# Value products with four column tiles, expert outputs at the end of a pair, and both masks ahead of the second sums

## The chip, the cores and the metric

One Trainium2 chip; the program runs on all 8 of its cores, each with its own four of the 32 sequences and with nothing sent between cores. The metric is the device time of the slowest core, in microseconds (us). Engines are called TensorE (PE, its weight loads PEld), VectorE (DVE), ScalarE (ACT), GpSimd (POOL) and SyncE (SP, which issues the DMAs of the loop).

## The reference

One pre-norm transformer layer in float32, for 32 sequences of 256 rows and 128 channels:

```python
x = x + attention(layernorm(x))     # 16 heads of 8 channels
x = x + experts(layernorm(x))       # 8 experts, the best 2 of each row
# attention, pe_k[q,k] = rel_k[clip(k - q, -64, 64) + 64], pe_v alike:
score = einsum('bhqd,bhkd->bhqk', q, k) + einsum('bhqd,qkd->bhqk', q, pe_k)
attn  = softmax(score)
ctx   = einsum('bhqk,bhkd->bhqd', attn, v) + einsum('bhqk,qkd->bhqd', attn, pe_v)
```

The change touches the last product, attn with pe_v, and the order in which expert outputs stand in the loop. Each expert computes silu(x w0) * (x w1), then a product with wo ("output"), which is scaled by the row's weight and added to the residual.

## The kernel before, in words

A core has 4 sequences (NB), each cut in two chunks of 128 queries. A chunk is a **unit** w of 8 slots (SL), and a slot works on two heads. The loop of every engine goes over **pairs** of slots (0, 2, 4, ...; a pair is named here by its even slot), and each engine has its own written-out order within a pair; semaphores alone join them. Unit w has slots 8w to 8w+7, but what follows from its softmax lies later: its value products stood after slots 8w+8 and 8w+10, its context after slot 8w+12.

TensorE's pair (lines 774 to 803): scores of both slots and position logits of slots six later; `hidden` for the first half of an expert; the first `transposes`; `output` of the expert before; `hidden` for the second half; the second `transposes`; then value products or the context where one is due. Between them stand steps of `chain(hs)`, which the tables PRE and POST place by slot and half slot: projections of the next sequence, and the output projection, second norm and gate of the last. In pairs 2 to 26 there are no experts yet, and four matmuls on zeros (`keep_busy`) stand ahead of the second transposes. Experts run from slot 28; slot 62 holds the last scores, and a tail of experts follows.

ScalarE's pair: copy the odd slot's logits, copy the first transposes (pT, L858), two exponentials (L843), the tanh of the expert (L865), copy the second transposes, two exponentials; after a context, a copy of it (L871). VectorE's pair: the row sums with the bias of the first slot (`head_logits`, L999), then the mask of the value products if there is one (`own_rows`, mown, L1010), the copy of the even slot's logits (L987), the second slot's sums, steps of the chain, the add of the expert's output (L1098), silu (L1080) and the gated product (L1086). SyncE stores the logits and loads them back skewed as the bias, two pairs ahead of their use. The loop of GpSimd does small steps of the chain.

**Value products** (L602): pe_v differs for every query, so for each group of 8 queries one matmul has a band of pe_v (128 keys by 64 columns, 8 queries of 8 channels) as weights and the 16 heads' probabilities of those 8 queries (128 columns) as moving data. Only the block of a query with itself is wanted, so VectorE multiplies all with a mask (`own`), and the context sums the blocks. 64 weight columns fill half of the array, so two groups share it as column tiles. One unit has 24 products, as one band reaches one or both key chunks; in the profile each is two weight loads and two matmuls (float32). Half of the queries fill the bank GX; then the mask empties it, and the second half follows in the next pair.

**Banks.** GX serves value products, context, outputs and some stacks; LX serves the chain. `gx_taken`, `lx_taken` hold the semaphores that free a bank, and `free` waits for them ahead of the next writer. An output in GX is freed by its two adds on VectorE (s_add). Transposes and the odd slot's logits share the bank PT, so the next pair's scores and logits wait until ScalarE has copied the second transposes.

Of the kernel before, what the change touches and what calls it, by code (L numbers as in the profile page):

```python
# [23 lines left out]
P = 128  # L24
B_ALL, S, D = 32, 256, 128
NB = B_ALL // CORES
H, HD = 16, 8
R = 64
NC = S // P
SL = 8  # L30
NU = NB * NC
NS = SL * NU
# [12 lines left out]

PRE = {"SUMS": (-16, 0), "NORM": (-14, 0), "ROWS_T": (-12, 0), "PROJECT": (-11, 0), "HI_LO": (-10, 0),
       "STACK0": (-8, 0), "STACK1": (-8, 0), "STACK2": (-6, 0), "STACK3": (-4, 0), "VALUES": (-9, 0)}
POST = {"CX0": (14, 0), "CX1": (22, 0), "CN_T": (23, 0), "OUT_PROJ": (24, 1), "NORM2": (25, 1), "XS": (26, 1),
        "GATE": (27, 0), "GATE_SUM": (28, 0), "WEIGHTS": (28, 1)}
EV_AT = (9, 11)  # L50
CTX_AT = (13, 13)

W_SLOT = (4, 6)
SPLIT_SLOT = (8, 10)
# [26 lines left out]
WO_SLOT_OF = {j: SLOT_OF[2 * j] + (4 if j >= J_TAIL else 2) for j in range(NJ)}  # L81
WO_AT = {}
# [4 lines left out]

def output_bank(j):

    if j >= J_TAIL:  # L90
        return 2 * (j % 2)
    return 0


def heads_of(n):
# [4 lines left out]
def ev_terms(c, t):  # L100

    if c == 0:
        return [(0, 15 - t)] + ([(1, 31 - t)] if t >= 8 else [])
    return ([(0, 7 - t)] if t < 8 else []) + [(1, 23 - t)]


NEV = 24
SMALL = (("ident", P), ("bqk", 2), ("ek_ref", NC), ("mask", 2), ("iota", NE), ("gate", NE),
         ("bv", D), ("ev_rows", HD), ("edge", 2 * D), ("bout", D), ("w_out", D))
SMALL_AT = {}  # L110
# [6 lines left out]
def layer_program(nc, x, w_qkv, small, sel_in, ek_win, pick_in, w0, w1, wo, out):  # L117
    ctx = ExitStack()
    with ctx:
        def sb(name, shape, dt=F32):  # L120
            return ctx.enter_context(nc.sbuf_tensor(name, shape, dt))
# [11 lines left out]
        edge = edge_f.rearrange("p (e d) -> p e d", e=2)  # L133
        wqkv_sb = sb("wqkv_sb", [P, 3 * D])
        ek_sign = sb("ek_sign", [P, 1])
        eighth = sb("eighth", [P, 2, 8])
        own = sb("own", [P, 2, 8])
        rsel = sb("rsel", [P, VS])
        sel = sb("sel", [P, 4, P], F32R)
        w01_hi = sb("w01_hi", [P, 2, NE, HID], F32R)  # L140
        w01_lo = sb("w01_lo", [P, 2, NE, HID], F32R)
        wo_sb = sb("wo_sb", [P, NE, NM, D])
        ek = sb("ek", [P, NC, WIN], F32R)
        evt = sb("evt", [P, NC, NEV, 64])
        mhalf = sb("mhalf", [P, NC])
        bout_far = sb("bout_far", [P, NC, D])

# [18 lines left out]
        pT = sb("pT", [P, 2, NC, H, P])  # L166
        mown = sb("mown", [P, 8, H, 16])
# [22 lines left out]
        ev_raw = late[:, 0:2048]  # L190
# [87 lines left out]
            {place(POST, k, b): b for b in range(NB)} for k in ("CN_T", "OUT_PROJ", "NORM2", "XS", "GATE",  # L278
                                                                "GATE_SUM", "WEIGHTS"))
        CX = {place(POST, f"CX{c}", b): (b, c) for b in range(NB) for c in range(NC)}  # L280
        EV, CTX = {}, {}
        for w in range(NU):
            for i in range(2):
                EV.setdefault(SL * w + EV_AT[i], []).append((w, i))
                CTX.setdefault(SL * w + CTX_AT[i], []).append((w, i))
        DONE = {WO_SLOT_OF[NE * b + NE - 1] + 1: b for b in range(NB)}

# [70 lines left out]
        def _(gp_):  # L358
# [35 lines left out]

            def value_rows(c):

                first = 8 * (1 - c)
                gp_.tensor_tensor(evt[:, c, :, :].rearrange("p n (q d) -> p (n q) d", d=HD),
                                  ev_raw[:, 64 * first:64 * (first + NEV)].rearrange("p (n d) -> p n d", d=HD),
                                  edge[:, 1 - c, 0:HD].unsqueeze(1).to_broadcast([P, 8 * NEV, HD]),  # L400
                                  ALU.subtract).then_inc(s_evt, 1)

            def own_queries():

                gp_.wait_ge(s_eighth, 1)
                for i in range(8):
                    gp_.tensor_copy(own[:, :, i:i + 1], eighth[:, :, 7 - i:8 - i]).then_inc(s_own, 1)

            def split(i, quarter):
                w_hi, w_lo = (w[:, i, :, :].rearrange("p n h -> p (n h)") for w in (w01_hi, w01_lo))  # L410
# [16 lines left out]
            for slot in range(SLOTS):  # L427
# [19 lines left out]
                for i in range(2):  # L447
                    k = (slot - SPLIT_SLOT[i]) // 4
# [4 lines left out]
        def _(pe):  # L453
# [145 lines left out]
                                  ident)  # L599
                last.then_inc(s_pt_ps, 1)  # L600

            def value_products(w, half):  # L602

                c = w % NC
                free(gx_taken)
                pe.wait_ge(s_pt, SL * (w + 1))
                if w < 2:
                    pe.wait_ge(s_evt, w + 1)
                for a in range(4):
                    terms = [ev_terms(c, 2 * (4 * half + a) + par) for par in range(2)]  # L610
                    for k in range(len(terms[0])):
                        for par in range(2):
                            t = 2 * (4 * half + a) + par
                            kc, at = terms[par][k]
                            last = mm(GX[64 * par:64 * par + 64, P * a:P * a + P], evt[:, c, at, :],  # L615
                                      pT[:, w % 2, kc, :, 8 * t:8 * t + 8], start=(k == 0),
                                      stop=(k == len(terms[0]) - 1))
                last.then_inc(s_ev_ps, 1)
                gx_taken.append((s_m, 2 * w + half + 1))

            def context(w, part):
                b = w // NC
# [40 lines left out]
            def output(j):  # L663
                b, e = divmod(j, NE)
                k = output_bank(j)
                taken = (gx_taken, lx_taken, rb_taken)[k]
                free(taken)
                pe.wait_ge(s_ug, j + 1)
                if j == 0:
                    pe.wait_ge(s_wo_in, 64)  # L670
                for c in range(NC):
                    for m in range(NM):
                        last = mm(OUTB[k][:, D * c:D * c + D], act_of[j % RING][:, S * m + P * c:S * m + P * c + P],  # L673
                                  wo_sb[:, e, m, :], start=(m == 0), stop=(m == NM - 1))
                last.then_inc(s_wo, 1)
                taken.append((s_add, 2 * j + 2))
# [97 lines left out]
            for slot in range(0, SLOTS, 2):  # L774
                fill = FILL.get(slot, (0, 0, 0))
                keep_busy(fill[0], H0)
                scores_and_logits(slot)
                if 2 * slot in STACK:
                    stacks(STACK[2 * slot])
                for h in HALVES.get(slot, []):  # L780
                    hidden(*divmod(h, 2))
                if slot == CONST_SLOT:
                    far_rows()
                chain(2 * slot)
                keep_busy(fill[1], H0)
                if 2 <= slot < NS + 2:
                    transposes(slot - 2)
                if slot == CONST_SLOT:
                    far_out()
                chain(2 * slot + 1)  # L790
                for j in WO_AT.get(slot, []):
                    output(j)
                for h in HALVES.get(slot + 1, []):
                    hidden(*divmod(h, 2))
                chain(2 * slot + 2)
                keep_busy(fill[2], H0)
                if 2 <= slot < NS + 2:
                    transposes(slot - 1)
                chain(2 * slot + 3)
                for half in EV.get(slot + 1, []):  # L800
                    value_products(*half)
                for part in CTX.get(slot + 1, []):
                    context(*part)

# [132 lines left out]
        def _(dve):  # L937
# [64 lines left out]
                                           accum_out=nmax[:, s % 2, i:i + 1]).then_inc(s_ttr, 1)  # L1002

            def own_rows(w, half):
                dve.wait_ge(s_ev_ps, 2 * w + half + 1)
                if w >= 1:
                    dve.wait_ge(s_pv, w)
                else:
                    dve.wait_ge(s_own, 8)
                V.tensor_tensor(mown[:, 4 * half:4 * half + 4, :, :].rearrange("p a h (e q) -> p (a h) e q", e=2),  # L1010
                                GX[:, :].rearrange("p (k q) -> p k q", q=8).unsqueeze(2).to_broadcast([P, 64, 2, 8]),
                                own[:, :, :].unsqueeze(1).to_broadcast([P, 64, 2, 8]),
                                ALU.mult).then_inc(s_m, 1)

            def context_rows(b, c):
# [140 lines left out]
            for slot in range(0, SLOTS, 2):  # L1156
                if slot < NS:
                    head_logits(slot)
                for half in EV.get(slot - 1, []):
                    own_rows(*half)  # L1160
                if slot + LEAD < NS:
                    take_logits(slot + LEAD)
                for b, g in STACK.get(2 * slot, []):
                    if g % 2 == 1:
                        take_stack(b, g, (GX, LX)[g // 2])
                if slot < NS:
                    head_logits(slot + 1)
                chain(2 * slot)
                if slot == CONST_SLOT:
                    dve.wait_ge(s_far_ps, 2)  # L1170
                    V.tensor_tensor(bout_far[:, :, :], LX[:, 0:NC * D].rearrange("p (c d) -> p c d", c=NC),
                                    bout_sb.unsqueeze(1).to_broadcast([P, NC, D]), ALU.add).then_inc(s_bout, 1)
                chain(2 * slot + 1)
                for j in WO_AT.get(slot, []):
                    add_expert(j)
                for h in HALVES.get(slot, []):
                    silu(h // 2)
                chain(2 * slot + 2)
                for h in HALVES.get(slot + 1, []):
                    gated(h // 2)  # L1180
                chain(2 * slot + 3)
# [66 lines left out]
```

## Time and profile before

| what | value |
|---|---|
| median of 3 runs | 270.6 us (270.37 to 270.92) |
| the profiled execution | 273.03 us |
| its span, slowest core (core 1) | 271.2 us |
| spans of the 8 cores | 267.2 to 271.2 us |
| TensorE busy (matmuls) | 225.6 us, 83% of the span |
| VectorE busy | 181.5 us, 67% |
| ScalarE busy | 139.4 us, 51% |
| TensorE's granted clock, mean of the core | 0.942 to 0.966 of 2.4 GHz |

The span runs from the first to the last instruction of core 1; 1.8 us of the profiled execution lie around it. A matmul's record is longer than the time it takes from the next one, since matmuls are pipelined; the chain of waits shows what each piece adds.

### The profile page before, as it was taken

To read this page: it belongs to the slowest core of one execution; us is meant where nothing else is said; L and a number is where in the kernel's file an instruction comes from. 1 tells how busy PE (TensorE), PEld (TensorE's weight loads), DVE (VectorE), ACT (ScalarE), POOL (GpSimd) and SP (SyncE) were. 2 spreads that over 40 slices of the span, in tenths; PEclk is the share of its full clock that TensorE was granted. 3 is DMA by queue.
4 is the path that set the end of the run, shared out by engine and by line. 5 is a ranking of instruction groups with operands and counts; after the bars stand their busy time and mean duration, and the time that the engine had idled before them with its cause. 6 is when DMAs were issued, how large, how long until landed. Compare 5 with 4: busy or idle time off the path is not lost.

```text
span 271.2 us, 6881 instructions; the slowest of 8 cores (267.2 to 271.2 us)
## 1 busy us (share of the span) xinstructions
PE 225.6 (83%) x2565; PEld 189.2 (70%) x2565; DVE 181.5 (67%) x599; ACT 139.4 (51%) x299; POOL 44.0 (16%) x64
## 2 busy tenths in 40 slices
PE   5671787898896799879978979899889898989994
PEld 1340554675574578868968868778878787889994
DVE  2541875466655739969666895776787655587984
ACT  1230679568566736757465654755755562133220
POOL 7032522423724110011101100000011000011000
PEclk9575599999999979999988999999999999999999
DMA  5957869898887764644445444646561000000000
GB/s 142 241 157 188 198 171 206 226 216 216 242 214 205 163 148 99 150 118 120 117 116 116 98 103 117 144 98 138 144 142 41 22 0 4 2 0 4 19 0 22
DMA packets 43697, 32.98 MB, mean 122 GB/s; under 512 B 1936, under 2 KB 43280, under 8 KB 43536
## 3 DMA queue, kind: packets, MB, share of 16 engines
q1 hardware_dynamic: 43232, 32.01, 48.5%
q10 hardware_dynamic: 432, 0.53, 0.9%
q8 instruction: 21, 0.34, 0.6%
q14 instruction: 12, 0.10, 0.2%
HBM read 18.38 MB, written 14.17 MB: 120 GB/s over the span
## 4 chain that ended last, share of the span: by engine, by line
PE 63%; DVE 15%; issue 7%; DMA 7%; ACT 7%; SPq 0%; DVEq 0%; ACTq 0%
PE gx_b L615 9%; PE pt_b L598 7%; PE gx_b L673 7%; PE gx_b L632 6%; PE h_b L658 4%; DMA bias<-lscr 4%; DVE mown L1010 4%; PE sa_b L547 4%; PE h_b L659 3%; PE h_b L660 3%; DVE sneg L999 3%; PE gx_b L635 3%; ACT pT L858 2%; PE rb_b L673 2%; PE h_b L680 2%
## 5 line engine op out<-in xcount | busy, mean ns | idle before, releaser
L843 ACT ACTIVATE prob<-sneg,nmax 128x256 f32<-128x256 f32 x128 | 57.6, 500 | 8.2 <-DVE nmax L999 8.2
L858 ACT ACTIVATE pT<-pt_b 128x512 f32<-128x512 f32 x64 | 38.2, 597 | 43.0 <-PE pt_b L598 42.7
L999 DVE CUSTOM_DVE_ANT_0 sneg<-sa_b,bias 128x256 f32<-128x256 f32 x64 | 24.6, 422 | 50.1 <-PE sa_b L547 37.1
L598 PE MATMUL pt_b<-small_sb,prob 128*128 128x128 f32 x256 | 41.0, 285 | 1.7 <-ACT pT L858 1.6
L598 PEld LDWEIGHTS pt_b<-small_sb,prob 128*128 128x128 f32 x256 | 30.5, 146 | 7.7 <-issue 5.8
L658 PE MATMUL h_b<-xw_hi,w_hi 128*128 128x256 f32 x104 | 34.0, 327 | 0.6 <-DVE ffn L1080 0.6
L615 PE MATMUL gx_b<-pT,evt 128*64 128x128 f32 x384 | 25.4, 283 | 8.2 <-ACT pT L858 4.7
L673 PE MATMUL gx_b<-wo_sb,ffn 128*128 128x128 f32 x200 | 27.5, 281 | 4.0 <-DVE mown L1010 4.0
L615 PEld LDWEIGHTS gx_b<-pT,evt 128*64 128x64 f32 x384 | 21.8, 141 | 11.6 <-issue 7.7
L660 PE MATMUL h_b<-xw_hi,w_lo 128*128 128x256 f32 x104 | 29.5, 284 | 0.0
L659 PE MATMUL h_b<-xw_lo,w_hi 128*128 128x256 f32 x104 | 29.5, 284 | 0.0
L673 PEld LDWEIGHTS gx_b<-wo_sb,ffn 128*128 128x128 f32 x200 | 24.5, 193 | 6.1 <-DVE mown L1010 6.0
L547 PE MATMUL sa_b<-qk 32*128 32x256 f32 x64 | 16.6, 341 | 11.4 <-DVE nmax L999 7.2
L999 DVE CUSTOM_DVE_ANT_0 sneg<-sb_b,bias 128x256 f32<-128x256 f32 x64 | 24.3, 418 | 0.0
L658 PEld LDWEIGHTS h_b<-xw_hi,w_hi 128*128 128x128 f32 x104 | 19.9, 191 | 3.6 <-DVE ffn L1080 0.9
L547 PEld LDWEIGHTS sa_b<-qk 32*128 32x128 f32 x64 | 10.0, 194 | 17.6 <-issue 10.1
L632 PE MATMUL gx_b<-pT,val 128*32 128x128 f32 x512 | 20.0, 274 | 2.2 <-DVE resid L1098 2.2
L865 ACT ACTIVATE ffn<-h_b 128x512 f32<-128x512 f32 x26 | 15.3, 587 | 12.5 <-PE h_b L660 12.5
L1010 DVE TENSOR_TENSOR mown<-gx_b,own 128x1024 f32<-128x1024 f32 x16 | 19.5, 1220 | 2.0 <-PE gx_b L615 2.0
L659 PEld LDWEIGHTS h_b<-xw_lo,w_hi 128*128 128x128 f32 x104 | 20.0, 192 | 0.0
L660 PEld LDWEIGHTS h_b<-xw_hi,w_lo 128*128 128x128 f32 x104 | 19.9, 191 | 0.0
L1098 DVE SCALAR_TENSOR_TENSOR resid<-gx_b,wf,resid 128x128 f32<-128x128 f32 x50 | 15.1, 343 | 6.6 <-PE gx_b L673 6.1
(157 smaller groups left out, 469.7 us busy)
## 6 DMA issues: line engine op xcount, KB each, us to landing
lscr<-lrow SPq DMA_DIRECT2D x32, 384.0 KB, 4.4
bias<-lscr SPq DMA_DIRECT2D x32, 384.0 KB, 6.0
lscr<-pT SPq DMA_DIRECT2D x4, 256.0 KB, 7.0
pT<-vscr SPq DMA_DIRECT2D x1, 1024.0 KB, 8.2
ffn<-w SPq DMA_DIRECT2D x4, 256.0 KB, 7.3
wo_sb<-w SPq DMA_DIRECT2D x4, 256.0 KB, 7.7
wo_sb<-wo SPq DMA_DIRECT2D x4, 256.0 KB, 7.0
resid<-x SPq DMA_DIRECT2D x4, 128.0 KB, 6.9
```

What stands on the lines that cost most here:

```text
L547: return mm(SCORE[s % 2][:, S * i:S * i + S], qk[rows, b % 2, g, 0, P * c:P * c + P], qk[rows, b % 2, g, 1, :], start=True, stop=True)
L598: last = tr(PT[:, S * kc + P * i:S * kc + P * i + P], prob[:, s % 4, i, P * kc:P * kc + P], ident)
L615: last = mm(GX[64 * par:64 * par + 64, P * a:P * a + P], evt[:, c, at, :], pT[:, w % 2, kc, :, 8 * t:8 * t + 8], start=(k == 0), stop=(k = ...
L632: mm(GX[32 * m:32 * m + 32, P * g:P * g + P], val[:, b % 2, kc, 4 * g + m, :], pT[:, w % 2, kc, 4 * g + m, :], start=(kc == 0), stop=False)
L658: mm(o_m, w01_hi[:, i, e, cols], xw_hi[:, b % 2, :], start=True, stop=False)
L659: mm(o_m, w01_hi[:, i, e, cols], xw_lo[:, b % 2, :], start=False, stop=False)
L660: last = mm(o_m, w01_lo[:, i, e, cols], xw_hi[:, b % 2, :], start=False, stop=True)
L673: last = mm(OUTB[k][:, D * c:D * c + D], act_of[j % RING][:, S * m + P * c:S * m + P * c + P], wo_sb[:, e, m, :], start=(m == 0), stop=(m ...
L843: f(prob[:, s % 4, i, :], sneg[:, s % 2, i, :], ACT.Exp, bias=nmax[:, s % 2, i:i + 1], scale=-1.0).then_inc(s_exp, 1)
L858: f(pT[:, w % 2, :, h0:h0 + 5:4, :], PT[:, :].rearrange("p (c h q) -> p c h q", c=NC, h=2), ACT.Copy).then_inc(s_pt, 1)
L999: V.tensor_tensor_reduce(out=sneg[:, s % 2, i, :], in0=SCORE[s % 2][:, S * i:S * i + S], in1=bias[:, q % 4, 2 * (s % 2) + i, col:col + S], ...
L1010: V.tensor_tensor(mown[:, 4 * half:4 * half + 4, :, :].rearrange("p a h (e q) -> p (a h) e q", e=2), GX[:, :].rearrange("p (k q) -> p k q" ...
```

## The change

Three things change. Value products take four queries each: weights of 32 columns, 64 moving columns, four column tiles, 48 products for a unit in place of 24, all in one pair (both halves fill GX at once: 8 groups of 64 columns), and both masks follow one another in the next pair, ahead of the even slot's logits and the second slot's sums. The context comes one pair earlier, in the pair of the masks. In pairs that hold neither value products nor a context, an expert's output goes to the end of the pair, behind the second transposes, and its add into the next pair of VectorE, behind the first sums. In the pair with the masks the output goes to LX in place of GX. CN_T and GATE of the chain move by half a slot, behind the second transposes.

```diff
-POST = {"CX0": (14, 0), "CX1": (22, 0), "CN_T": (23, 0), "OUT_PROJ": (24, 1), "NORM2": (25, 1), "XS": (26, 1),
-        "GATE": (27, 0), "GATE_SUM": (28, 0), "WEIGHTS": (28, 1)}
-EV_AT = (9, 11)
-CTX_AT = (13, 13)
+POST = {"CX0": (14, 0), "CX1": (22, 0), "CN_T": (23, 1), "OUT_PROJ": (24, 1), "NORM2": (25, 1), "XS": (26, 1),
+        "GATE": (27, 1), "GATE_SUM": (28, 0), "WEIGHTS": (28, 1)}
+EV_AT = 9
+CTX_AT = (11,11)
...
 def output_bank(j):
     if j >= J_TAIL:
         return 2 * (j % 2)
-    return 0
+    return 1 if WO_SLOT_OF[j] % SL == (EV_AT + 1) % SL else 0
+
+def output_last(s):
+    return s < NS and s % SL not in ((EV_AT - 1) % SL, (CTX_AT[0] - 1) % SL)
...
     if c == 0:
-        return [(0, 15 - t)] + ([(1, 31 - t)] if t >= 8 else [])
-    return ([(0, 7 - t)] if t < 8 else []) + [(1, 23 - t)]
-NEV = 24
+        return [(0, 31 - t)] + ([(1, 63 - t)] if t >= 16 else [])
+    return ([(0, 15 - t)] if t < 16 else []) + [(1, 47 - t)]
+NEV = 48
...
-        eighth = sb("eighth", [P, 2, 8])
-        own = sb("own", [P, 2, 8])
+        eighth = sb("eighth", [P, 4, 4])
+        own = sb("own", [P, 4, 4])
-        evt = sb("evt", [P, NC, NEV, 64])
+        evt = sb("evt", [P, NC, NEV, 32])
...
-            def value_products(w, half):
+            def value_products(w):
                 c = w % NC
                 free(gx_taken)
                 pe.wait_ge(s_pt, SL * (w + 1))
                 if w < 2:
                     pe.wait_ge(s_evt, w + 1)
-                for a in range(4):
-                    terms = [ev_terms(c, 2 * (4 * half + a) + par) for par in range(2)]
+                for a in range(8):
+                    terms = [ev_terms(c, 4 * a + m) for m in range(4)]
                     for k in range(len(terms[0])):
-                        for par in range(2):
-                            t = 2 * (4 * half + a) + par
-                            kc, at = terms[par][k]
-                            last = mm(GX[64 * par:64 * par + 64, P * a:P * a + P], evt[:, c, at, :],
-                                      pT[:, w % 2, kc, :, 8 * t:8 * t + 8], start=(k == 0),
+                        for m in range(4):
+                            t = 4 * a + m
+                            kc, at = terms[m][k]
+                            last = mm(GX[32 * m:32 * m + 32, 64 * a:64 * a + 64], evt[:, c, at, :],
+                                      pT[:, w % 2, kc, :, 4 * t:4 * t + 4], start=(k == 0),
                                       stop=(k == len(terms[0]) - 1))
                 last.then_inc(s_ev_ps, 1)
-                gx_taken.append((s_m, 2 * w + half + 1))
+                gx_taken.append((s_m, 2 * w + 2))
...
                 chain(2 * slot + 1)
-                for j in WO_AT.get(slot, []):
-                    output(j)
+                if not output_last(slot):
+                    for j in WO_AT.get(slot, []):
+                        output(j)
                 for h in HALVES.get(slot + 1, []):
                     hidden(*divmod(h, 2))
...
                 chain(2 * slot + 3)
-                for half in EV.get(slot + 1, []):
-                    value_products(*half)
+                if output_last(slot):
+                    for j in WO_AT.get(slot, []):
+                        output(j)
+                if slot + 1 in EV:
+                    value_products(EV[slot + 1])
                 for part in CTX.get(slot + 1, []):
                     context(*part)
...
             for slot in range(0, SLOTS, 2):
                 if slot < NS:
                     head_logits(slot)
-                for half in EV.get(slot - 1, []):
-                    own_rows(*half)
+                if output_last(slot - 2):
+                    for j in WO_AT.get(slot - 2, []):
+                        add_expert(j)
+                if slot - 1 in EV:
+                    own_rows(EV[slot - 1], 0)
+                    own_rows(EV[slot - 1], 1)
                 if slot + LEAD < NS:
                     take_logits(slot + LEAD)
...
                 chain(2 * slot + 1)
-                for j in WO_AT.get(slot, []):
-                    add_expert(j)
+                if not output_last(slot):
+                    for j in WO_AT.get(slot, []):
+                        add_expert(j)
```

The rest of the diff follows from four queries in place of eight: `own_rows` waits for one count of s_ev_ps for a unit and reads columns 256 half to 256 half + 255 of GX as 64 blocks of 4, with the same 1,024 products on each partition; `own_queries` makes 4 copies in place of 8; `value_rows` makes the same number of elements.

## Rows read from the trace of the kernel before

**Rows 1.** Busy time of each engine over the span, the page of core 1.

```profile
PE 225.6 (83%) x2565; PEld 189.2 (70%) x2565; DVE 181.5 (67%) x599; ACT 139.4 (51%) x299; POOL 44.0 (16%) x64
```

**Rows 2.** Windows, core 1: three early units, four units, tail (length, busy, clock).

```profile
42.57:112.32 69.75, 58.64 (x765) 45.24 (x764) 43.02 (x163) 45.98 (x102) 19.70 (x24) 0.98 0.79 193
112.32:140.00 27.68, 24.14 (x304) 21.43 (x305) 20.67 (x66) 16.78 (x37) 2.92 (x4) 1.00 0.52 125
140.00:169.98 29.98, 26.42 (x318) 23.88 (x319) 22.68 (x82) 17.25 (x39) 1.65 (x3) 0.94 0.44 103
169.98:195.15 25.17, 22.41 (x294) 20.01 (x295) 18.40 (x57) 15.85 (x35) 0.00 (x0) 1.00 0.55 128
195.15:216.50 21.35, 18.90 (x254) 16.86 (x254) 16.81 (x64) 11.69 (x27) 1.65 (x3) 1.00 0.33 79
216.50:236.25 19.75, 17.92 (x244) 16.27 (x240) 11.43 (x26) 6.75 (x13) 0.00 (x0) 1.00 0.01 2
```

**Rows 3.** Windows of core 1: pairs 48, 50, 52 and 54, one each.

```profile
169.98:176.57 6.59, 5.81 (x68) 5.29 (x68) 4.43 (x14) 4.37 (x10) 0.00 (x0) 1.00 0.66 153
176.57:182.34 5.77, 5.17 (x55) 4.41 (x54) 4.95 (x14) 3.29 (x8) 0.00 (x0) 1.00 0.37 98
182.34:189.83 7.49, 6.89 (x134) 6.11 (x133) 4.95 (x14) 4.23 (x10) 0.00 (x0) 1.00 0.64 130
189.83:195.15 5.32, 4.54 (x46) 4.20 (x43) 4.07 (x15) 3.95 (x9) 0.00 (x0) 1.00 0.49 127
```

**Rows 4.** Chain of waits, pairs 48 to 52 (start, us added, what).

```profile
171.39 0.46 PE pt_b L598 x4
171.85 0.89 PE gx_b L673 x8
...
173.46 0.45 PE pt_b L598 x4
173.94 0.61 ACT pT L858
...
174.68 1.97 PE gx_b L615 x32
...
177.89 1.15 DVE mown L1010
179.08 1.16 PE gx_b L673 x8
...
181.38 1.02 PE gx_b L615 x16
...
187.14 0.57 PE gx_b L632 x16
...
187.94 0.44 PE gx_b L632 x16
```

**Rows 5.** Timeline of ScalarE in pair 48 (start, us, what, idle before).

```profile
171.89 0.60 ACT L858 ACTIVATE pT<-pt_b 128x512 f32<-128x512 f32 x1 [0.81 <-PE pt_b L598]
172.38 0.90 ACT L843 ACTIVATE prob<-sneg,nmax 128x256 f32<-128x256 f32 x2
173.19 0.58 ACT L865 ACTIVATE ffn<-h_b 128x512 f32<-128x512 f32 x1
```

**Rows 6.** TensorE, line 632, window 130.28 to 130.345 (first 0.05 us of a context).

```profile
L632 PEld LDWEIGHTS gx_b<-pT,val x8: 106/108/109, 130.3 to 130.3; 128*32 128x32 f32 x8
L632 PE MATMUL gx_b<-pT,val x4: 297/297/297, 130.3 to 130.3; 128*32 128x128 f32 x4
```

**Rows 7.** Timeline of ScalarE in pair 42, core 1.

```profile
152.32 0.38 ACT L899 ACTIVATE xs<-lx_b 128x256 f32<-128x256 f32 x1
```

**Rows 8.** DMA issues, of the page: bias loads, us to landing.

```profile
bias<-lscr SPq DMA_DIRECT2D x32, 384.0 KB, 6.0
```

**Rows 9.** Window of pair 26 on core 1 (clock 0.80).

```profile
92.14:100.82 8.68, 7.36 (x65) 5.69 (x63) 4.09 (x19) 4.42 (x10) 0.72 (x1) 0.80 0.67 155
```

**Rows 10.** Window of pair 26 on core 2 (clock 1.00).

```profile
89.61:96.67 7.06, 5.68 (x64) 4.37 (x64) 4.10 (x19) 4.42 (x10) 0.72 (x1) 1.00 0.58 154
```

More of the change, by code:

```diff
@@ L280, in layer_program @@
         CX = {place(POST, f"CX{c}", b): (b, c) for b in range(NB) for c in range(NC)}
-        EV, CTX = {}, {}
+        EV = {SL * w + EV_AT: w for w in range(NU)}
+        CTX = {}
         for w in range(NU):
             for i in range(2):
-                EV.setdefault(SL * w + EV_AT[i], []).append((w, i))
                 CTX.setdefault(SL * w + CTX_AT[i], []).append((w, i))
@@ L395, in value_rows @@
             def value_rows(c):
-                first = 8 * (1 - c)
+                first = 16 * (1 - c)
                 gp_.tensor_tensor(evt[:, c, :, :].rearrange("p n (q d) -> p (n q) d", d=HD),
-                                  ev_raw[:, 64 * first:64 * (first + NEV)].rearrange("p (n d) -> p n d", d=HD),
-                                  edge[:, 1 - c, 0:HD].unsqueeze(1).to_broadcast([P, 8 * NEV, HD]),
+                                  ev_raw[:, 32 * first:32 * (first + NEV)].rearrange("p (n d) -> p n d", d=HD),
+                                  edge[:, 1 - c, 0:HD].unsqueeze(1).to_broadcast([P, 4 * NEV, HD]),
                                   ALU.subtract).then_inc(s_evt, 1)
@@ L405, in own_queries @@
                 gp_.wait_ge(s_eighth, 1)
-                for i in range(8):
-                    gp_.tensor_copy(own[:, :, i:i + 1], eighth[:, :, 7 - i:8 - i]).then_inc(s_own, 1)
+                for i in range(4):
+                    gp_.tensor_copy(own[:, :, i:i + 1], eighth[:, :, 3 - i:4 - i]).then_inc(s_own, 1)
             def split(i, quarter):
@@ L1004, in own_rows @@
             def own_rows(w, half):
-                dve.wait_ge(s_ev_ps, 2 * w + half + 1)
+                dve.wait_ge(s_ev_ps, w + 1)
                 if w >= 1:
@@ L1008, in own_rows @@
                 else:
[L1009 to L1012, printed above, removed]
+                    dve.wait_ge(s_own, 4)
+                V.tensor_tensor(mown[:, 4 * half:4 * half + 4, :, :].rearrange("p a h (e q) -> p (a h) e q", e=4),
+                                GX[:, S * half:S * half + S].rearrange("p (k q) -> p k q", q=4).unsqueeze(2)
+                                .to_broadcast([P, 64, 4, 4]),
+                                own[:, :, :].unsqueeze(1).to_broadcast([P, 64, 4, 4]),
                                 ALU.mult).then_inc(s_m, 1)
```

## The prediction, made before the kernel ran

> **What bounds the kernel now.** I read the page first: TensorE 225.6 us of 271.2, VectorE 181.5, ScalarE 139.4 [rows 1]. A reader could take it for a kernel bound by TensorE alone, but a matmul's record overlaps the next, so I went on to the windows. In unit w=5 (pairs 48 to 54, 25.17 us, clock 1.00 throughout) each pair is longer than TensorE's busy time by 0.6 to 0.8 us [rows 3]. The chain says where that lies. In pair 48 the second transposes end at 173.91, ScalarE copies them from 173.94, and the value products start at 174.68: 0.74 us from the copy's start, in which TensorE waits [rows 4]. A pair that ends in transposes (54 here) has the same wait ahead of its next scores. In pair 50 the mask (1.15 us in the chain) holds GX, so the expert's output ends 3.67 us after the pair's start (179.08 + 1.16 - 176.57), where pair 48's ends at 2.76 (171.85 + 0.89 - 169.98): 0.91 us of wait, and pair 52 has it again [rows 3, 4]. So the stage with experts is bound by TensorE's order of work plus two kinds of wait, on ScalarE's copy and on the mask. About 1.8 us of the profiled execution (273.0) lie around its span; the median of the runs, 270.6, is 2.4 under it. I size terms on the span and take the sum off the median.
>
> **Value products.** A unit has one group of 16 records (8 products) and one of 32. In the chain they add 1.02 and, up to the next pair's start, 1.89 us (176.57 - 174.68) [rows 3, 4]. The difference, 0.87, is 16 records or 8 couples of column tiles: 0.109 us for a couple, and a fixed 0.15 at the start. With four tiles the context's L632 adds 0.44 for 16 records, so again 0.11 for a round, but of four [rows 4]. A round of 128 moving columns takes 0.109 whether two or four tiles share it, so I read the columns as the price and halve it for 64. After: 96 matmul records are 24 rounds of 0.0545, 1.31, plus 0.15, 1.46 us. Before 2.91. Gain 1.45 a unit, **11.6 us** for 8 units. Bounds: no gain by columns (24 rounds at 0.109 and 0.15, 2.77) leaves 1.1 us in all; loads that aren't hidden are a rival below. I take the value near the low end, since two and four tiles give the same round: what is issued doesn't set it. Twelve instructions of that kind started within 0.065 us [rows 6].
>
> That is where a rule speaks against the change. The Trainium skill, page "TensorE: Matmul & The Clock Gate", section "Wait — 56ns, not 53.3ns?", states that the time from start to start never drops below about 25 ns however small the matmul is. By it 96 records would take an estimated 2.4 us and the gain would shrink to about 3 us in all. In this trace eight loads and four matmuls share 65 ns, so it doesn't hold between different column tiles in a burst; whether it holds for the mean no row shows.
>
> **The order, in a plain unit**, replayed pair by pair with these durations (w=5).
> - First pair (48): the output now finds GX held by the output of the pair before, whose add stands behind the first sums on VectorE: 0.18 us late. Then 4.88 to the value products and 1.46: 6.35, and 7.0 where VectorE comes late from the pair before, as after pair 46 (below).
> - Second pair (50): the output in LX doesn't wait (0.91 gone), no second half (1.02 gone), the context comes in (189.83 - 187.14, 2.7): 6.6. The new wait is the context's for both masks. They start 1.3 after the pair's start (177.89 - 176.57) and take 1.15 each, done at 3.6 [rows 3, 4]; TensorE arrives at 3.8. So it costs nothing here, but the cover is the output and two hidden halves. What queues behind the second mask on VectorE (logit copy, second sums, add, silu, gate) goes back 1.15, and ends 6.7 after the start, ahead of the next pair's sums at 7.1.
> - Third pair (52): context and wait gone, the output behind the transposes. TensorE alone would need 4.0. ScalarE's order now decides: copy 1.91 after the pair's start, two exponentials from 2.40, tanh from 3.21 and 0.5 for it, so the second copy at 3.7 (171.89, 172.38, 173.19 less 169.98 [rows 3, 5]), and scores 0.74 later: 4.5 in place of 7.49. So of the 0.74 that the output is to fill, only some 0.3 is won.
> - Fourth pair (54): 5.05 in place of 5.32, for the same reason.
>
> Sum 23.15 against 25.17 [rows 3]: 2.0 won, 1.45 of it the value products. The mask's waits (1.8) are won too and mostly given back: later adds, ScalarE, VectorE.
>
> **The other units**, replayed alike; these are estimates from the same durations.
> - w=3, 27.68 before [rows 2]: 24.85. Pair 36 is 3.4 shorter without its context; pair 38 gains nothing, as CN_T waits for the value copy on VectorE as before.
> - w=4, 29.98 [rows 2], with 1.6 us of lower clock that I leave in both: 29.7. Two new waits eat what pair 44 gains (4.3). In pair 40 two stacks stand at the start and use GX, held by the output of pair 38 until VectorE has added it behind the sums: 1.4, with what follows 1.9. In pair 42 XS and the output now both use LX: the output waits until ScalarE has copied XS, at 152.32 to 152.70, some 4.5 after the pair's start, because that copy stands behind exponentials and tanh [rows 7]; then GATE waits for the output's add. 2.4 more for the pair.
> - w=6 without its last pair, 21.35 [rows 2]: 19.7. Pair 58 has the LX wait again (+2.15), pair 60 loses context, mask and the gate's wait (-4.3).
> - Last pair and tail, 19.75 [rows 2]: 17.65; beyond it the order is the old one.
> - w=0 to 2, 69.75 [rows 2]: 68.2. No outputs here, so the masks are not covered: context waits until 3.7 where TensorE arrives near 2.4 to 2.8 (pairs 10, 18). The third pair shrinks to 3.2 to 3.7, so bias loads, 6.0 us to landing [rows 8] and two pairs ahead, arrive some 1 us late at pairs 14 and 22. Against that stands the gain of 4.35 from the products.
>
> Sum: 1.55 + 2.85 + 0.25 + 2.0 + 1.65 + 2.1 = **10.4 us**. Span 271.2 to 260.8; from the median, 270.6 - 10.4 = **260.2**. GpSimd makes 4 copies in place of 8 and as many elements; nobody waits for either behind the first unit. No DMA is added or moved.
>
> **The rivals.**
> - *Issue sets the round (0.18).* The 0.109 of four tiles is 27 ns a matmul and may be the rate at which loads and matmuls come, which happens to equal the columns' price. Then 96 records take 2.6 to 2.77 us, the gain is 1.1, and the time is 260.2 + 10.5 = 270.7; a rate between gives 262 to 269. For it: no row shows a faster mean. Against: the equal rounds of two and four tiles, and the burst.
> - *Clock (0.14).* TensorE now idles 1.3 to 2.2 us in pairs 10, 18, 40, 42 and 58. Pair 26, which idles over 1 us, took 8.68 on core 1 at a mean granted clock of 0.80 (so partly at the lower level, 1.2 GHz) and 7.06 on core 2 at 1.00 [rows 9, 10]: 1.6 us for a fall. One to five falls: 262 to 268. Against: the new order fills pair 26 itself, and without the two falls of this core (units 2 and 4 at a mean below 1.00) it would be 257.
> - *Weight loads not hidden (0.08), the slower end.* A load of 32 columns has a record of 106 to 110 ns [rows 6], twice the new round of 0.0545. Place: each round of the value products. If a tile's next matmul waits for the whole load behind its last matmul, a round costs 0.11 + 0.055 = 0.165, a unit 4.1 us, in all 21 us more than forecast: 281. It decides slower from a round of 0.11 on. Against: the context's rounds of 0.11 leave no room for a load of 0.11 behind a matmul, so the two overlap now.
> - *The waits cost more than replayed (0.04)*, either sign.
>
> **How the numbers follow.** My forecast has 0.56. A difference of 0.2% (0.5 us) is about what a measurement of this kernel can tell from none. Faster: 0.56, 0.14, the rate between (0.10) and half of the last rival, 0.82. The full issue bound (0.08) lies at 270.7: same 0.04, slower 0.04. Slower: that, 0.08 and 0.02, 0.14. The range reaches from 257 (no falls of the clock), less 0.5 for the other waits, 256.5, to 269.5, which holds falls and most rates between; left out are the full issue bound, the loads and the rest, under 0.2.
>
> **What would show it.** Right: the value products of a unit as one stretch of about 1.46 us; pairs 52 and 54 at 4.5 and 5.05, with TensorE's wait ahead of the scores small and ScalarE without a gap between tanh and copy; pair 50 at 6.6; no wait of an output for the mask. Pairs 40, 42 and 58 should be longer than before, by 1.9, 2.4 and 2.15, waiting for the adds in GX and LX and for the XS copy. Wrong: a stretch of 2.5 us or more; granted clock under 1.00 in more windows than now; or VectorE's sums starting over 1 us after their scores in most pairs, which would make it the bound.

## The result and the profile after

The changed kernel takes 263.33 us (median of 4 runs, 261.75 to 264.97) against 270.59 us, a ratio of 0.9731 (95% interval 0.9664 to 0.9798). Measured again (e9) it took 264.59 us (5 runs, 263.92 to 267.21) against 271.06, 0.9761 (0.9698 to 0.9824). So it is faster by 6.5 to 7.3 us where 10.4 was forecast. The time is inside the range, 3.1 and 4.4 us above the number. Medians here and below leave out the few runs in which the cores of a die ran at a lower clock throughout and the time was some per cent longer.

The first profiled execution took 261.75 us. Its page, with the span, TensorE's busy time and the group of the value products, answers to [rows 1]:

```profile
span 259.2 us, 7629 instructions; the slowest of 8 cores (254.3 to 259.2 us)
...
PE 212.9 (82%) x2941; PEld 179.8 (69%) x2949; DVE 179.6 (69%) x599; ACT 138.4 (53%) x299; POOL 43.5 (17%) x60
...
L622 PE MATMUL gx_b<-pT,evt 128*32 128x64 f32 x768 | 12.4, 220 | 7.1 <-ACT pT L869 4.7
```

TensorE is busy 12.7 us less, with more matmul records. The windows of the slowest core (4) by stage answer to [rows 2]: pairs 8 to 30, 32 to 38, 40 to 46, 48 to 54, 56 to 60, and 62 to the end. Columns: stretch, its sum, busy time and count of each engine, granted clock, DMA share, GB/s.

```profile
41.12:105.84 64.72, 53.06 (x901) 40.88 (x907) 42.23 (x160) 45.66 (x102) 19.69 (x24) 1.00 0.77 206
105.84:130.93 25.09, 22.88 (x352) 20.37 (x352) 20.50 (x67) 17.09 (x38) 2.95 (x4) 1.00 0.57 135
130.93:160.96 30.03, 25.14 (x368) 22.85 (x367) 22.38 (x81) 16.86 (x39) 1.65 (x3) 0.94 0.46 101
160.96:184.83 23.87, 21.48 (x342) 18.96 (x342) 17.89 (x58) 15.40 (x35) 0.00 (x0) 1.00 0.63 140
184.83:206.56 21.73, 18.85 (x304) 17.28 (x304) 16.23 (x63) 11.26 (x27) 1.65 (x3) 0.92 0.31 74
206.56:259.16 52.60, 46.50 (x541) 44.48 (x540) 38.77 (x104) 15.46 (x31) 1.66 (x3) 0.99 0.03 9
```

Two stages have a clock well below 1.00. Before, with its slowest core (1), the last stretch was 271.24 - 216.50 = 54.74 us. The pairs of w=5 on core 4, against [rows 3]:

```profile
160.96:167.60 6.64, 5.66 (x133) 4.99 (x134) 5.05 (x17) 4.37 (x10) 0.00 (x0) 1.00 0.83 167
167.60:175.41 7.81, 6.80 (x138) 6.12 (x133) 6.00 (x15) 3.77 (x8) 0.00 (x0) 1.00 0.48 96
175.41:179.85 4.44, 4.14 (x40) 3.63 (x37) 2.52 (x10) 3.49 (x8) 0.00 (x0) 1.00 0.59 154
179.85:184.83 4.98, 4.88 (x42) 4.22 (x42) 4.32 (x17) 3.77 (x10) 0.00 (x0) 1.00 0.64 162
```

The value products of pair 48 are one stretch, which starts 1.48 us ahead of the next pair. In pair 52 ScalarE goes from the tanh (L876) to the second copy (L869) without a gap, and the next scores start 0.74 us after the copy, with 0.24 us of wait. TensorE in pair 48, then ScalarE and TensorE in pair 52:

```profile
166.12 1.55 PE L622 MATMUL gx_b<-pT,evt 128*32 128x64 f32 x96 [0.78 <-ACT pT L869]
...
178.64 0.59 ACT L876 ACTIVATE ffn<-h_b 128x512 f32<-128x512 f32 x1
179.11 0.60 ACT L869 ACTIVATE pT<-pt_b 128x512 f32<-128x512 f32 x1
...
179.85 0.35 PE L554 MATMUL sa_b<-qk 32*128 32x256 f32 x1 [0.24 <-ACT pT L869]
```

Pair 50 is 1.2 us longer than forecast; the timeline of TensorE there says why. One stop of 1.01 us stands between the second and the third of four transposes, with no releaser:

```profile
170.95 0.38 PE L605 MATMUL pt_b<-small_sb,prob 128*128 128x128 f32 x2
172.34 0.38 PE L605 MATMUL pt_b<-small_sb,prob 128*128 128x128 f32 x2 [1.01 <-issue]
```

Pairs 40, 42, 44, 58 and 60 on core 4, where waits were forecast to come or go:

```profile
130.93:139.70 8.77, 6.56 (x145) 5.95 (x145) 6.58 (x23) 4.72 (x11) 0.93 (x2) 1.00 0.56 116
139.70:151.17 11.47, 9.45 (x149) 8.78 (x142) 7.11 (x24) 4.94 (x11) 0.73 (x1) 0.85 0.33 71
151.17:156.02 4.85, 4.54 (x45) 4.07 (x42) 4.10 (x19) 3.59 (x9) 0.00 (x0) 1.00 0.36 88
191.50:202.48 10.98, 8.96 (x142) 8.30 (x135) 6.65 (x23) 3.96 (x9) 0.72 (x1) 0.84 0.21 51
202.48:206.56 4.08, 4.00 (x37) 3.57 (x34) 3.20 (x17) 2.89 (x7) 0.00 (x0) 1.00 0.00 0
```

The waits of core 4 have, for LX (us in all, times, longest):

```profile
PE lx_b L680 <- ACT xs L910: 4.0, 2, 2.0
```

The output in pairs 42 and 58 waits 2.0 us each for ScalarE's XS copy, and on this core the granted clock falls in both. Pair 58 in steps of 2 us:

```profile
193.00:195.00 2.00, 0.56 (x6) 0.32 (x3) 2.00 (x2) 1.62 (x4) 0.00 (x0) 1.00 0.61 182
195.00:197.00 2.00, 1.42 (x11) 1.43 (x12) 1.00 (x6) 0.94 (x3) 0.72 (x1) 0.96 0.00 0
197.00:199.00 2.00, 2.00 (x12) 2.00 (x11) 1.67 (x4) 0.26 (x1) 0.00 (x0) 0.50 0.00 0
```

TensorE is busy 0.56 of the 2 us ahead, then 1.42, and then runs at 0.50, the lower level of 1.2 GHz. On cores without a fall pair 42 takes 9.89 (core 0). The table has the median over eight cores of each stretch, from one execution of each kernel (pair 40's fall is in the 29.96 of before, the fall of pair 40 or 42 in the changed kernel's 29.99; its 20.96 lies between four cores with a fall in pair 58 and four without):

| pairs | before | products alone (e1) | changed | all waits (e8) |
|---|---|---|---|---|
| 8 to 30 | 67.91 | 66.28 | 64.53 | 65.19 |
| 32 to 38 | 27.68 | 26.63 | 25.09 | 23.75 |
| 40 to 46 | 29.96 | 27.11 | 29.99 | 25.73 |
| 48 to 54 | 25.19 | 24.12 | 22.97 | 22.70 |
| 56 to 60 | 21.35 | 20.04 | 20.96 | 17.63 |
| 62 to end | 54.75 | 53.74 | 52.60 | 53.16 |

### The profile page after: what moved, and what is told of

Its sections match the earlier page's. It is cut to its first block, busy times and chain, and to the rows that moved or that the text cites. A ratio compares the mean times of both kernels' runs of the same rounds, so it can differ in the third digit from the quotient of the medians.

```text
span 259.2 us, 7629 instructions; the slowest of 8 cores (254.3 to 259.2 us)
## 1 busy us (share of the span) xinstructions
PE 212.9 (82%) x2941; PEld 179.8 (69%) x2949; DVE 179.6 (69%) x599; ACT 138.4 (53%) x299; POOL 43.5 (17%) x60
## 4 chain that ended last, share of the span: by engine, by line
PE 59%; DMA 12%; DVE 9%; ACT 9%; issue 9%; SPq 0%; DVEq 0%; ACTq 0%
PE pt_b L605 7%; DMA bias<-lscr 7%; PE gx_b L639 6%; PE h_b L665 5%; PE gx_b L680 4%; PE gx_b L622 4%; ACT prob L854 4%; PE h_b L667 4%; PE h_b L666 4%; DMA lscr<-lrow 3%; PE sa_b L554 3%; PE h_b L687 3%; PE rb_b L680 3%; PE gx_b L642 2%; ACT pT L869 2%
## 5 line engine op out<-in xcount | busy, mean ns | idle before, releaser
L869 ACT ACTIVATE pT<-pt_b 128x512 f32<-128x512 f32 x64 | 38.2, 596 | 38.7 <-PE pt_b L605 38.4
L639 PE MATMUL gx_b<-pT,val 128*32 128x128 f32 x512 | 21.7, 283 | 2.1 <-DVE mown L1021 2.1
L680 PE MATMUL gx_b<-wo_sb,ffn 128*128 128x128 f32 x160 | 21.5, 277 | 0.4 <-DVE resid L1110 0.4
L876 ACT ACTIVATE ffn<-h_b 128x512 f32<-128x512 f32 x26 | 15.3, 588 | 11.9 <-PE h_b L667 11.9
L1092 DVE SCALAR_TENSOR_TENSOR ffn<-ffn,h_b 128x512 f32<-128x512 f32 x26 | 17.7, 680 | 5.7 <-ACT ffn L876 5.5
L680 PEld LDWEIGHTS gx_b<-wo_sb,ffn 128*128 128x128 f32 x160 | 19.4, 191 | 1.0 <-DVE resid L1110 0.9
L1021 DVE TENSOR_TENSOR mown<-gx_b,own 128x1024 f32<-128x1024 f32 x16 | 18.8, 1217 | 1.6 <-PE gx_b L622 1.6
L1098 DVE TENSOR_TENSOR ffn<-ffn,h_b 128x512 f32<-128x512 f32 x26 | 17.8, 686 | 0.8
L622 PE MATMUL gx_b<-pT,evt 128*32 128x64 f32 x768 | 12.4, 220 | 7.1 <-ACT pT L869 4.7
```

The costliest lines, as they stand in the source:

```text
L622: last = mm(GX[32 * m:32 * m + 32, 64 * a:64 * a + 64], evt[:, c, at, :], pT[:, w % 2, kc, :, 4 * t:4 * t + 4], start=(k == 0), stop=(k == ...
L639: mm(GX[32 * m:32 * m + 32, P * g:P * g + P], val[:, b % 2, kc, 4 * g + m, :], pT[:, w % 2, kc, 4 * g + m, :], start=(kc == 0), stop=False)
L869: f(pT[:, w % 2, :, h0:h0 + 5:4, :], PT[:, :].rearrange("p (c h q) -> p c h q", c=NC, h=2), ACT.Copy).then_inc(s_pt, 1)
```

## The experiments

**The products of four queries in the old order (e1).** Two stretches for a unit, of 32 and 64 records, outputs and context where they were:

```diff
...
-                for a in range(4):
-                    terms = [ev_terms(c, 2 * (4 * half + a) + par) for par in range(2)]
+                for a in range(4 * half, 4 * half + 4):
+                    terms = [ev_terms(c, 4 * a + m) for m in range(4)]
...
```

> The kernel before with one part of the change: products of four queries in four column tiles, in the old order (half a unit behind slots 8w+8 and 8w+10, one mask for each, context behind 8w+12, outputs in the middle). Columns set the round: the two stretches of a unit fall from 1.03 and 1.89 us to some 0.6 and 1.0, 1.3 us a unit, 10.4 us in all, so about 260 us, and the new order is worth nothing or less by itself. Issue sets it: stretches and time as before, 270 us, within 1.

264.89 us, ratio 0.975 (0.9679 to 0.9821); the changed kernel on the same chip 264.59. So 260, the forecast if the columns set the round, was missed, and 270 as well. Pairs 48 and 50 of its slowest core (3):

```profile
166.18:171.90 5.72, 4.94 (x100) 4.50 (x101) 4.41 (x14) 4.37 (x10) 0.00 (x0) 1.00 0.62 177
171.90:177.50 5.60, 4.80 (x77) 4.09 (x70) 4.93 (x14) 3.12 (x7) 0.00 (x0) 1.00 0.29 78
```

Against [rows 3], pair 48 loses 0.87, what 16 rounds of 0.0545 in place of 16 of 0.109 make, so the columns are the price and "issue sets the round" falls. Pair 50 loses only 0.17 where 8 such rounds make 0.44: shortening the stretch is not passed on whole there. The unit gains 1.07 here, not 1.45. In pairs 40 to 46 the 2.85 of the table are not the products' alone: the fall of pair 40, on seven of eight cores before, is on none here (8.20 and 6.20). The nearly equal medians say that the rest of the change, taken together, brought nothing more that they can show: by the table it gains in four stretches, 1.75, 1.54, 1.15 and 1.14, and gives back 2.9 in pairs 40 to 46 and 0.9 in 56 to 60.

**All outputs in the middle of their pairs (e2).**

```diff
-    return s < NS and s % SL not in ((EV_AT - 1) % SL, (CTX_AT[0] - 1) % SL)
+    return False
```

> The changed kernel with every output back in the middle of its pair and its add in the same pair. My replay: pairs that end in transposes get 0.3 longer (eight pairs, 2.4 us), pair 40 gets 1.4 to 1.9 shorter, pair 48 about 0.6 and pairs 32 and 56 about 0.2, so the time stays within 1 us of the changed kernel. Rival (an output at the end fills the whole wait of 0.74 on ScalarE's copy): nine pairs lose 0.7 each, 5 to 6 us slower than the changed kernel.

261.75 us, 0.9676 (0.9573 to 0.9778), against 264.59 for the changed kernel; the intervals overlap. So moving the outputs last is worth nothing in sum, and the rival (5 to 6 us slower without it) falls. Pair 40 is 7.68 in place of 8.77 (no stack waits for a late add), pair 38 5.67 in place of 6.57; pair 52 is 4.73 in place of 4.44 (core 0).

**The XS copy ahead of the exponentials on ScalarE (e3).**

```diff
+                chain(2 * slot + 1)
                 if slot < NS:
...
-                chain(2 * slot + 1)
                 chain(2 * slot + 2)
```

> The changed kernel with ScalarE's copy of XS (and its rounded copy) ahead of the two exponentials and the tanh in pairs 26, 42, 58 and 74. If the output's wait in LX for that copy is what makes pairs 42 and 58 long, both get 1.2 to 1.7 us shorter, and 1.8 more goes in pair 58 if TensorE's clock doesn't fall there: 258.5 to 261 us. Rival (GATE's wait for the add on VectorE sets the end of these pairs): each gains under 0.5, time within 1 us of the changed kernel.

259.46 us, 0.9559 (0.9488 to 0.963). Pairs 42 and 58 on its slowest core (7):

```profile
144.28:152.93 8.65, 7.91 (x149) 7.30 (x144) 6.94 (x24) 4.94 (x11) 0.73 (x1) 1.00 0.34 86
192.06:200.21 8.15, 7.41 (x143) 6.82 (x136) 6.48 (x23) 3.96 (x9) 0.73 (x1) 1.00 0.28 77
```

and its wait for LX:

```profile
PE lx_b L680 <- ACT xs L910: 1.5, 2, 0.7
```

The two waits shrink from 4.0 to 1.5 us in all, and all eight cores pass pair 58 without a fall (pairs 56 to 60 take 18.88 to 18.92 on each, against 20.17 to 21.76). In pair 42 there is none either. The wait and the fall hang together: 5.1 us below the changed kernel on that chip, of which 2.5 are the waits. A wait of 2 us does not always bring a fall, though: in the changed kernel it did in pair 58 on four of eight cores, and on six in e9.

**The second mask behind the second sums (e4).**

```diff
                     own_rows(EV[slot - 1], 0)
-                    own_rows(EV[slot - 1], 1)
...
                     head_logits(slot + 1)
+                if slot - 1 in EV:
+                    own_rows(EV[slot - 1], 1)
```

> The changed kernel with the second mask behind the logit copy and the second sums. Masks on the path: the context starts 1.0 to 1.2 us later in each second pair, some 7 to 9 us in all, near 271 us. Rival (the second sums, 1.2 us earlier, give it back to ScalarE and the next pair): within 1 us of the changed kernel.

271.19 us, 0.998 (0.994 to 1.002): the whole gain is gone. Pairs 50 and 36 on core 0, and a stop of TensorE inside the scores of pair 36:

```profile
179.77:187.36 7.59, 6.70 (x139) 6.12 (x134) 6.00 (x15) 3.76 (x8) 0.00 (x0) 1.00 0.39 106
123.71:135.00 11.29, 7.81 (x46) 6.94 (x42) 3.84 (x13) 4.13 (x9) 0.00 (x0) 0.70 0.34 85
...
127.58 0.57 PE L554 MATMUL sa_b<-qk 32*128 32x256 f32 x1 [3.48 <-issue]
```

The context's wait for the mask on that core (2.1 us in all in the changed kernel on core 4):

```profile
PE gx_b L639 <- DVE mown L1021: 6.9, 5, 2.3
```

At full clock pairs 10, 18, 26, 34 and 50 are longer by 0.95 to 1.2 each (7.59 for 50, against 6.63), 5.2 us together; pairs 42 and 58 are no longer than in the changed kernel. The cover that the prediction counted on, masks done at 3.6 and TensorE there at 3.8, is real and as thin as it said. But the mask is not the whole loss of 6.6 us against 264.59, and the forecast of 271 came out with some luck. In the profiled execution, which took 273.54, seven of eight cores stop for 1.29 to 3.48 us in the scores of pair 36, which takes 6.47 to 11.29 on them, with a fall behind the stop on five, and 4.91 on the core without one. Each stop ends 1.22 to 1.50 us after a packet of the instruction queue, the mark of the stops in e7 below.

**The output of pair 38 alone in the middle (e5).**

```diff
-    return s < NS and s % SL not in ((EV_AT - 1) % SL, (CTX_AT[0] - 1) % SL)
+    return s < NS and s % SL not in ((EV_AT - 1) % SL, (CTX_AT[0] - 1) % SL) and s != 38
```

> The changed kernel with the output of pair 38 alone back in the middle of its pair. If the late add holds GX for the two stacks of pair 40, pairs 38 and 40 together get 1.5 to 2.0 us shorter (15.3 in the changed kernel) and no other pair changes: some 1.5 to 2 us faster than the changed kernel. Rival (the stacks wait for something else): 38 and 40 together within 0.5 us.

260.66 us, 0.9614 (0.9547 to 0.9682). Pairs 38 and 40 (core 3):

```profile
126.85:132.86 6.01, 5.52 (x48) 4.70 (x47) 5.98 (x21) 4.24 (x10) 1.27 (x1) 1.00 0.57 133
132.86:140.65 7.79, 6.54 (x144) 5.90 (x144) 6.13 (x22) 5.17 (x12) 0.93 (x2) 1.00 0.68 153
```

Together 13.80, where the changed kernel has 6.57 + 8.77 = 15.34: the late output and its late add cost 1.5 us, 0.6 of it in pair 38 and 1.0 in pair 40.

**The output of pair 58 in RB in place of LX (e6).**

```diff
+    if WO_SLOT_OF[j] == 58:
+        return 2
     return 1 if WO_SLOT_OF[j] % SL == (EV_AT + 1) % SL else 0
```

> The changed kernel with the output of pair 58 in the bank RB, which holds no logits any more by then, in place of LX. If LX (the XS copy, then GATE behind the add) makes pair 58 long, it falls from 11.0 us to 6.6 to 7.2, as its idle time and the fall of TensorE's clock both go: 3.5 to 4.2 us faster than the changed kernel. Rival (the masks or VectorE set this pair): not under 8.5.

259.97 us, 0.959 (0.9514 to 0.9666). Pair 58 (core 3):

```profile
194.04:201.41 7.37, 7.37 (x141) 6.80 (x134) 6.47 (x23) 3.85 (x9) 0.73 (x1) 1.00 0.23 58
```

TensorE has no idle time left in it. 10.98 becomes 7.37: 2.0 us of wait and 1.6 of the fall that followed. None of the eight cores has a fall there.

**Every value product made twice (e7).** The same sums, with the second making over the first:

```diff
-                    for k in range(len(terms[0])):
+                    for k in list(range(len(terms[0]))) * 2:
```

> The changed kernel with every value product made twice into the same place: 96 more couples of load and matmul records in a unit. Columns set the round: each stretch grows by 24 rounds of 0.0545, 1.31 us, 8 times, so 10.5 us slower than the changed kernel. If the supply of instructions bounds so long a stretch, it grows by more than 1.31 us and stops appear inside it or just behind it; if single rounds are bound by issue, by 2.6 us a unit.

291.87 us, 1.0753 (1.0677 to 1.0828): 28.5 us above the changed kernel's 263.33 (the two were not measured side by side), where the columns alone make 8 x 1.33 = 10.7. Pairs 32 and 48 on its slowest core (2):

```profile
121.62:129.59 7.97, 6.99 (x228) 6.31 (x228) 5.54 (x21) 4.37 (x10) 0.93 (x2) 1.00 0.69 154
181.17:193.39 12.22, 7.84 (x228) 6.85 (x228) 5.05 (x17) 4.37 (x10) 0.00 (x0) 0.95 0.49 123
```

TensorE's timeline of the two stretches:

```profile
126.78 2.89 PE L622 MATMUL gx_b<-pT,evt 128*32 128x64 f32 x192 [0.78 <-ACT pT L869]
...
186.32 2.67 PE L622 MATMUL gx_b<-pT,evt 128*32 128x64 f32 x164 [0.78 <-ACT pT L869]
192.39 1.07 PE L622 MATMUL gx_b<-pT,evt 128*32 128x64 f32 x28 [3.41 <-issue]
```

Where nothing interrupts, the doubling costs the columns: pair 32 goes from 6.64 to 7.97, 1.33 for 24 more rounds, 0.0554 each. Half to three quarters of the other 18 us are stops inside a stretch. In the DMA view, from 189.9 to 191.0 us, the only packet on the core is one of the instruction queue:

```profile
DMA packets 1, 0.02 MB, mean 15 GB/s; under 512 B 0, under 2 KB 0, under 8 KB 0
...
q8 instruction: 1, 0.02, 5.2%
```

It ends at 190.88, and the stretch goes on at 192.39. Over the eight cores there are 41 stops of 0.67 to 4.04 us inside a stretch, and each ends 1.26 to 1.54 us after a packet of that queue (16 KB) has ended. 40 of them lie in the same five stretches on every core, those of pairs 8, 16, 24, 48 and 62, which speaks for the place in the program. And the packets go with TensorE's instructions: the edit makes 1,536 more loads and matmuls on a core (192 a unit), and a core has 30 packets of 16 KB in this queue where the changed kernel has 24, so 64 bytes for each. The stops sum to 8.7 to 13.6 us a core. Part of what is left to 28.5 is lower clock behind them (pair 50, behind the stop of pair 48, takes 9.13 us at 0.69 on core 2, against 6.63); the rest wasn't broken down. The stop of pair 50 in the changed kernel has the same mark: the last packet ended at 170.89, 1.46 ahead of the restart at 172.34.

**All waits of the new order mended at once (e8).** XS copy early; outputs last only in pairs 36, 44, 46, 52, 54 and 62; outputs of pairs 42 and 58 in RB, the former behind GATE. Core of the diff against the changed kernel:

```diff
+    if WO_SLOT_OF[j] in (42, 58):
+        return 2
...
-    return s < NS and s % SL not in ((EV_AT - 1) % SL, (CTX_AT[0] - 1) % SL)
+    return s in (36, 44, 46, 52, 54, 62)
...
+                chain(2 * slot + 1)
                 if slot < NS:
```

> The changed kernel with the new waits taken away: ScalarE's copy of XS early; outputs of pairs 30, 38 and 60 in the middle again; the output of pair 58 in RB; the output of pair 42 in RB behind GATE, ahead of the context. By the pairs measured so far: 38 and 40 together 2 us less, 42 near 8.0 (from 9.9), 58 near 6.9 (from 11.0), 30, 32 and 60 together 0.4 less: about 8 us faster than the changed kernel, 255 us. If the pairs behind give the time back, 258 or more.

254.22 us (252.71 to 255.06), 0.9357 (0.9294 to 0.9421). It beats the kernel before and the changed kernel. Pairs 40, 42, 58 and 60 (core 0):

```profile
130.39:139.83 9.44, 8.19 (x145) 7.56 (x145) 6.25 (x22) 5.17 (x12) 0.93 (x2) 0.82 0.40 119
139.83:148.22 8.39, 7.93 (x150) 7.29 (x144) 6.75 (x23) 4.84 (x11) 0.73 (x1) 1.00 0.35 93
188.13:195.26 7.13, 7.13 (x141) 6.78 (x134) 6.46 (x23) 3.86 (x9) 0.74 (x1) 1.00 0.40 92
195.26:199.09 3.83, 3.83 (x36) 3.53 (x33) 3.10 (x18) 2.57 (x6) 0.00 (x0) 1.00 0.00 0
```

Pairs 58 and 60 are TensorE's own time. A fall in pair 40 stays on core 0 alone; without it that pair takes 7.80 (core 5). On core 4 TensorE stops for 1.7 us ahead of pair 44, with the mark of e7 (1.54 us after a packet of the instruction queue), and the clock falls in pair 44 (5.87 us at 0.71, against 4.86).

**The changed kernel once more (e9)**, with no edit.

> The changed kernel once more, to see where its runs differ. If the spread of its times (261.75 to 264.97) comes of how many falls of the granted clock and stops of TensorE without a wait a run has, the times spread over about 3 us again (261 to 265), and the pairs with neither (32, 48, 52, 56, 60) keep their lengths within 0.1 us (6.64, 6.64, 4.44, 6.67, 4.08), while pairs 42, 50 and 58 and those with value products differ by 0.5 to 2 us from the first profile. If the spread is a matter of the chip as a whole, all pairs stretch by the same share, about 1%.

The profiled execution took 264.13 us. Pairs 18, 24, 50 and 58 of its slowest core (3):

```profile
67.29:76.83 9.54, 6.88 (x122) 5.61 (x116) 4.71 (x13) 3.38 (x7) 6.52 (x8) 0.82 0.72 184
85.88:94.74 8.86, 6.89 (x129) 4.76 (x129) 4.38 (x17) 5.30 (x12) 1.42 (x3) 0.81 0.70 195
...
172.84:179.48 6.64, 6.64 (x140) 6.10 (x134) 6.00 (x15) 3.78 (x8) 0.00 (x0) 1.00 0.20 59
195.56:204.97 9.41, 7.39 (x141) 6.80 (x134) 6.57 (x23) 3.96 (x9) 0.73 (x1) 1.00 0.15 42
```

VectorE's wait for the bias in pairs 8 to 30 of core 6:

```profile
DVE sneg L1010 <- DMA bias<-lscr: 9.3, 4, 3.5
```

Pairs 32, 48, 52, 56 and 60 keep their lengths within 0.01 us (6.63, 6.64, 4.44, 6.67, 4.08). What differs is local. Pairs 8 to 30 take from 62.95 us (first profile, core 1, no fall, 1.8 us of wait for the bias) to 68.92 (this one, core 3, falls in pairs 18 and 24, 5.2 us of that wait); core 6 waits 9.3 us and takes 66.94. Pair 16 is the place where late bias is paid: VectorE's sums start late, ScalarE's exponentials behind them, and then the pT copy that the value products need. The view puts that stop down to "issue", but the copy stands in ScalarE's timeline, so it is no stop of the kind in e7. The slowest core sets the time, and it is the one that meets more of these.

## Why the prediction held in its mechanism and missed in size

**Value products.** Held. The stretch starts at 166.12 and the next pair at 167.60: 1.48 us, forecast 1.46. This also settles the rule of the Trainium skill weighed there (page "TensorE: Matmul & The Clock Gate", section "Wait — 56ns, not 53.3ns?"): 96 more records cost 1.33 us in e7, 13.9 ns from start to start on the mean, so across four column tiles its 25 ns is no floor. Weight loads of 110 ns were hidden throughout; had a round cost the 0.165 of that rival, the stretch would be 4 us. Both rivals fall.

**The plain unit.** Forecast 7.0, 6.6, 4.5 and 5.05; found 6.64, 6.63 (without the stop), 4.44 and 4.98, or 22.69 against 23.15, and 23.87 with the stop. ScalarE's order limits the third pair as said.

**Waits in pairs 40 to 60.** Without a fall of the clock pair 42 was to be 7.48 + 2.4 = 9.9 and is 9.89; pair 58 7.05 + 2.15 = 9.2 and is 9.41; pair 44 9.19 - 4.3 = 4.9 and is 4.85; pair 60 3.83 and is 4.08. Pair 40 was to be 8.20 + 1.9 with its fall in both; it is 8.77 without one and 10.36 with one (core 1).

**The clock, the term that was missed.** The forecast left one fall in w=4 and none after it. The fall of w=4 stayed on six of eight cores: in pair 42, where the new wait is, on five in the first profile and two in e9, and in pair 40 on one and four. But the new wait in pair 58 brings one of its own on four of eight cores in the first profile and six in e9, 1.6 us (10.98 against 9.41): w=6 is 21.73 where 19.7 was forecast, and e3 and e6 show that it goes with the wait. The rival "clock" priced it rightly at 1.6 a fall and gave it 0.14; the 262 to 268 that it gave is where the time came out. It should have been in the forecast, since the forecast itself put 2.15 us of idle time there. Against it works the early fall of pair 26, on five cores before and on none after, as the rival's "against" said (8.68 to 6.58). But pair 24 has one in its place on three cores, two in e9 (7.33 to 8.99). From pair 8 to 60 the eight cores had 13 falls together before (pairs with a mean clock under 0.9), and 14 and 17 after.

**The sum.** On the slowest cores of the two profiles, in the order of the stretches from pair 8 on, the change made -5.0, -2.6, 0.05, -1.3, 0.4 and -2.1, and the head, ahead of pair 8, differed by -1.45: 12.1. Forecast were -1.55, -2.85, -0.25, -2.0, -1.65 and -2.1. With e9's slowest core they are -0.8, -2.6, 0.0, -2.5, -1.2, -2.1 and -0.4 for the head, 9.6. So a sum of 10.4 made against one span came out between 9.6 and 12.1.

**The step that failed is the last: "take the sum off the median".** The sum was made for one core, and the time is that of the slowest of eight. The spans of all cores in every run show what that does. In the kernel before, the median core of a run took 267.8 us (28 runs measured beside the experiments), and the slowest was 1.2 to 1.6 us above it. In the changed kernel the median core took 257.8 (the four runs of the result) and 258.9 (e9), and the slowest was 3.0 and 3.7 above it. So the median core gained 9 to 10 of the forecast 10.4, and 1.5 to 2.2 us of what is missing went into the spread of the cores, which the forecast put at nothing. The span on which the terms were sized was also no common one: its execution was 2.4 above its median, and its median core 1.7 above 267.8. What a fall or late bias happened to cost that core could so be counted as a gain for every run.

Pairs 8 to 30 alone differ by 3.9 us between cores of one kernel before (65.98 to 69.83), and by 5.7 after (63.25 to 68.92 in e9). The spread doesn't need the fall of pair 58: in e1 the slowest core is 4.0 above the median one, and in its profile the cores agree within 0.1 us in each stretch of the table from pair 32 on, and differ in the head and in pairs 8 to 30 alone. Why the cores spread more than before is open.

## What to carry to other kernels

In this kernel small matmuls on four column tiles cost their moving columns, not their number, in stretches of 96 records and of 192 that nothing interrupts; what long stretches cost beyond that came as stops of microseconds, not as a slower rate. When an order is changed, price each new idle stretch of TensorE twice: the wait, and a fall of the granted clock behind it, which came on about half of the cores here. And size a change against several cores and executions: where the time is that of the slowest of eight cores, part of each core's gain can be lost in a wider spread between them.

## What the runs showed of the hardware that was not expected

TensorE stops with no wait in the middle of equal instructions. With 192 loads and 192 matmuls in a row the stops take 0.67 to 4.04 us, each ending 1.26 to 1.54 us after a 16 KB packet of the instruction queue; the changed kernel, with 96 in a row, has none inside the value products in either profile, but stops with the same mark elsewhere. In the first profile four cores stop for 0.19 to 1.01 us in the transposes of pair 50, and three for 0.34 in the scores of pair 36. In e8 two cores stop in pair 50 (0.54 and 0.26), and in e4 seven in pair 36, for up to 3.48 us. That the late packet is the cause is inferred from the times; why it comes late was not tried.
